# Attention scores on half of TensorE's rows: K unpadded, a triangle in two half-height matmuls, four items copied by ScalarE

### Which function is being tuned?

```python
xn = _layernorm(x, axis=-1)
Q = jnp.einsum('bse,ned->nbsd', xn, WQ)
K = jnp.einsum('bse,ned->nbsd', xn, WK)
scores = jnp.einsum('nbsd,nbSd->nbsS', K, Q) / jnp.sqrt(jnp.float32(d))   # d = 64
scores = jnp.triu(scores)
scores = jnp.where(scores == 0, jnp.finfo(jnp.float32).min, scores)
attn = jax.nn.softmax(scores, axis=-1)
inp_down = jnp.einsum('bse,ned->nbsd', xn, WV_down)
v_down = jnp.einsum('nbss,nbsd->nbsd', attn, inp_down)
V = jnp.einsum('nbsd,nde->nbse', v_down, WV_up)
s = xn + jnp.mean(V, axis=0)
...
# mixture: top 2 of 16 experts by softmax(xn @ gate_w.T), weights renormalised
out = sum over the two experts of weight * (silu(xn @ gate.T) * (xn @ up.T)) @ down.T
x = x + s * silu(out)
```

### Which lines change?

K is kept once, in `kT`, head 0 on partitions 0 to 63 and head 1 on 64 to 127. A score matmul takes the 64 partitions of its head from `kT` and `qT`. The triangle is two matmuls of 64 partitions, the identity and triangle as before and a second pair, `swapped_ident` and `swapped_tri`, which writes the rows of the other half. ScalarE copies K in one instruction instead of two, and copies items 3, 5, 7 and 9 instead of 3 and 7. Two buffers of the experts' stage move out of `kz`. The order of the items, the slots and the waits of each item are as before.

```diff
--- before.py
+++ after.py
@@ -66,7 +66,7 @@
 ITEM = items()
 
 
-COPIED = [3, 7]
+COPIED = [3, 5, 7, 9]
 
 
 def width(i):
@@ -137,6 +137,8 @@
         ident = sb("ident", [P, P])
         ident_bf = sb("ident_bf", [P, P], BF16)
         tri_bf = sb("tri_bf", [P, P], BF16)
+        swapped_ident = sb("swapped_ident", [P, P], BF16)
+        swapped_tri = sb("swapped_tri", [P, P], BF16)
         earlier_bf = sb("earlier_bf", [P, P], BF16)
         ones_bf = sb("ones_bf", [P, P], BF16)
         zero_row = sb("zero_row", [P, EMB])
@@ -160,7 +162,8 @@
         wq_sb = sb("wq_sb", [P, P])
         wk_sb = sb("wk_sb", [P, P])
         qT = sb("qT", [P, SETS, SEQ])
-        kz = sb("kz", [P, SETS, 2, SEQ])
+        kT = sb("kT", [P, SETS, SEQ])
+        gate_buf = sb("gate_buf", [P, 2, WAYS, INNER])
         copied_sc = sb("copied_sc", [P, RING, SEQ], BF16)
         zero_mark = sb("zero_mark", [P, 4, SEQ], BF16)
         masked = sb("masked", [P, MASKED, SEQ])
@@ -178,10 +181,9 @@
             return flat[:, start:end].rearrange(f"p ({names}) -> p {names}", **{f"b{k}": n for k, n in enumerate(shape)}), end
 
 
-        xgT, end = within(kz, 0, WAYS, P)
-        hT, end = within(kz, end, WAYS, P)
-        th, end = within(kz, end, WAYS, INNER)
-        yv, end = within(kz, end, WAYS, INNER)
+        xgT, end = within(kT, 0, WAYS, P)
+        hT, end = within(kT, end, WAYS, P)
+        th, yv = gate_buf[:, 0, :, :], gate_buf[:, 1, :, :]
         yo, end = within(qT, 0, WAYS, EMB)
 
         sq = prod[:, :, :].rearrange("p (a t) e -> p a t e", a=2)
@@ -219,9 +221,9 @@
         x_in = [sem(f"x_in{c}") for c in range(4)]
         gw_in, moe_w_in, val_w_in, qk_w_in = sem("gw_in"), sem("moe_w_in"), sem("val_w_in"), sem("qk_w_in")
         out_done = [sem(f"out_done{r}") for r in range(RING)]
-        consts, zeros, zero_row_set, list_zero, hm_zero = sem("consts"), sem("zeros"), sem("zero_row_set"), sem("list_zero"), sem("hm_zero")
-
-        dve_step, pool_step = sem("dve_step"), sem("pool_step")
+        consts, zero_row_set, list_zero, hm_zero = sem("consts"), sem("zero_row_set"), sem("list_zero"), sem("hm_zero")
+
+        triangles, dve_step, pool_step = sem("triangles"), sem("dve_step"), sem("pool_step")
         centred, squared, var_ready, std_ready = sem("centred"), sem("squared"), sem("var_ready"), sem("std_ready")
         xn_ready, xnT_ps, xnT_ready = sem("xn_ready"), sem("xnT_ps"), sem("xnT_ready")
         logits_ready, logits_in = sem("logits_ready"), sem("logits_in")
@@ -356,16 +358,19 @@
             step(nc.gpsimd.memset(tri_bf[:, :], 0.0))
             nc.gpsimd.affine_select(out=tri_bf[:, :], in_=tri_bf[:, :], compare_op=ALU.is_ge, fill=NEG,
                                     base=0, pattern=[[1, P]], channel_multiplier=-1).then_inc(consts, 1)
+            step(nc.gpsimd.memset(swapped_ident[:, :], 0.0))
+            step(nc.gpsimd.memset(swapped_tri[:, :], 0.0))
+            for h in range(2):
+                half, base = slice(h * HDIM, (h + 1) * HDIM), (1 - h) * HDIM
+                nc.gpsimd.affine_select(out=swapped_ident[half, :], in_=swapped_ident[half, :], compare_op=ALU.not_equal, fill=1.0,
+                                        base=base, pattern=[[-1, P]], channel_multiplier=1).then_inc(triangles, 1)
+                nc.gpsimd.affine_select(out=swapped_tri[half, :], in_=swapped_tri[half, :], compare_op=ALU.is_ge, fill=NEG,
+                                        base=-base, pattern=[[1, P]], channel_multiplier=-1).then_inc(triangles, 1)
+                pool.wait_ge(triangles, 2 * (h + 1))
             nc.gpsimd.memset(eps_t[:, :], EPS).then_inc(consts, 1)
             nc.gpsimd.iota(iota_e[:, :], pattern=[[1, EXPERTS]], base=0, channel_multiplier=0,
                            allow_small_or_imprecise_dtypes=True).then_inc(consts, 1)
             nc.gpsimd.memset(zero_row[:, :], 0.0).then_inc(zero_row_set, 1)
-
-            pool.wait_ge(zero_row_set, 1)
-            for h in range(2):
-                other = slice((1 - h) * HDIM, (2 - h) * HDIM)
-                nc.gpsimd.memset(kz[other, :, h, :], 0.0).then_inc(zeros, 1)
-                pool.wait_ge(zeros, h + 1)
 
             nc.gpsimd.iota(iota_tile[:, :], pattern=[[1, FLOW + TURN]], base=-GATE_UP, channel_multiplier=0,
                            allow_small_or_imprecise_dtypes=True).then_inc(consts, 1)
@@ -534,13 +539,7 @@
 
                 act.wait_ge(proj_ready, 2 * u + k + 1)
                 src = ps[:, 2 * r * BANK:(2 * r + 2) * BANK]
-                if k == 0:
-                    ins = nc.scalar.activation(qT[:, s, :], src, ACT.Copy)
-                else:
-                    for h in range(2):
-                        d = slice(h * HDIM, (h + 1) * HDIM)
-                        ins = nc.scalar.activation(kz[d, s, h, :], src[d, :], ACT.Copy)
-                ins.then_inc(qk_ready, 1)
+                nc.scalar.activation((qT, kT)[k][:, s, :], src, ACT.Copy).then_inc(qk_ready, 1)
 
 
             def square(c):
@@ -713,12 +712,14 @@
 
 
                 at = slot * 2 * BANK + off
-                nc.tensor.matmul(ps[:, at + lo:at + hi], kz[:, s, h, P * i:P * (i + 1)], qT[:, s, P * i + lo:P * i + hi],
+                d = slice(h * HDIM, (h + 1) * HDIM)
+                nc.tensor.matmul(ps[:, at + lo:at + hi], kT[d, s, P * i:P * (i + 1)], qT[d, s, P * i + lo:P * i + hi],
                                  start=True, stop=lo > 0)
 
-            def triangle(slot, off):
-                at = slot * 2 * BANK + off
-                return nc.tensor.matmul(ps[:, at:at + P], ident_bf[:, :], tri_bf[:, :], start=False, stop=True)
+            def triangle(slot, h, off):
+                at, d = slot * 2 * BANK + off, slice(h * HDIM, (h + 1) * HDIM)
+                nc.tensor.matmul(ps[:, at:at + P], ident_bf[d, :], tri_bf[d, :], start=False, stop=False)
+                return nc.tensor.matmul(ps[:, at:at + P], swapped_ident[d, :], swapped_tri[d, :], start=False, stop=True)
 
             def wait_slot(u, at, last):
 
@@ -760,11 +761,11 @@
                             for lo, hi in ((0, min(BANK, width(i))), (BANK, width(i))):
                                 if lo < hi:
                                     scores(slot, h, s, i, off, lo, hi)
-                            ins = triangle(slot, off)
+                            ins = triangle(slot, h, off)
                         ins.then_inc(scores_ready, 1)
 
             pe.wait_ge(consts, 2)
-            pe.wait_ge(zeros, 2)
+            pe.wait_ge(triangles, 4)
             attn_body(0, True, False)
             with pe.Fori(1, PAIRS - 1) as hp:
                 attn_body(hp, False, False)
```

### Where does the old version spend its time?

One profiled execution on the slowest core, in us unless ns is written; L12 is line 12 of the kernel. 1 busy time (PEld: TensorE's weight loads), 2 busy tenths in 40 slices (PEclk: granted clock), 3 DMA queues, 4 the chain that ended last, 5 costly groups with the idle time before them and its releaser, 6 DMA issues.

```text
span 1031.0 us, 16768 instructions
## 1 busy us (share of the span) xinstructions
PE 928.1 (90%) x3778; PEld 533.3 (52%) x3779; DVE 852.2 (83%) x1941; ACT 662.5 (64%) x1511; POOL 205.4 (20%) x394
## 2 busy tenths in 40 slices
PE   3998899998999999899999999999994888899998
PEld 2643444444444444444444444444443677577777
DVE  7499989998998999899899989989994767466665
ACT  2386677877878777777777768777774556222222
POOL 2000024500222221112222110000000200455553
PEclk9899899999999999999999999999996999899999
DMA  9311111111122211111222111121113444111111
GB/s 323 111 42 41 47 41 42 42 47 42 52 77 78 54 54 57 52 52 57 96 54 57 57 52 41 46 73 52 43 42 93 116 111 110 46 46 43 46 46 39
DMA packets 119898, 67.45 MB, mean 65 GB/s; under 512 B 72224, under 2 KB 113184, under 8 KB 115488
## 3 DMA queue, kind: packets, MB, share of 16 engines
q1 hardware_dynamic: 104224, 53.24, 17.9%
q0 software_dynamic: 4096, 8.40, 3.0%
q10 hardware_dynamic: 11520, 5.25, 1.8%
HBM read 16.52 MB, written 50.33 MB: 65 GB/s over the span
## 4 chain that ended last, share of the span: by engine, by line
PE 63%; issue 12%; DVE 6%; ACT 5%; DMA 1%; DVEq 1%; POOL 0%; ACTq 0%; SPq 0%; POOLq 0%
PE ps L716 33%; PE ps L671 8%; PE ps L836 6%; PE ps L822 5%; PE ps L782 4%; DVE masked L962 3%; PE ps L829 3%; ACT kz L542 2%; ACT ex L598 2%; PE ps L793 2%; PE ps L721 2%; DVE zero_mark L951 1%; PE ps L777 1%; PE ps L788 1%; DVE nmax L962 1%
## 5 line engine op out<-in xcount | busy, mean ns | idle before, releaser
L716 PE MATMUL ps<-qT,kz 128*128 128x512 f32 (+3 forms) x1536 | 573.9, 509 | 47.3 <-DVE nmax L962 31.5
L598 ACT ACTIVATE ex<-masked,nmax 128x512 f32<-128x512 f32 (+7 forms) x512 | 392.3, 768 | 30.2 <-DVE nmax L962 16.4
L716 PEld LDWEIGHTS ps<-qT,kz 128*128 128x128 f32 x1536 | 257.5, 191 | 295.4 <-issue 201.2
L962 DVE CUSTOM_DVE_ANT_0 masked<-ps,zero_mark 128x512 f32<-128x512 f32 (+7 forms) x512 | 370.5, 751 | 7.8 <-DVE zero_mark L951 7.8
L951 DVE TENSOR_SCALAR zero_mark<-ps 128x1024 bf16<-128x1024 f32 (+3 forms) x320 | 299.7, 953 | 56.6 <-PE ps L721 53.3
L450 POOL COPY all_nmax<-nmax 128x16 f32 (+1 forms) x32 | 6.6, 207 | 613.8 <-ACT ex L598 613.8
L721 PE MATMUL ps<-tri_bf,ident_bf 128*128 128x128 bf16 x512 | 112.2, 219 | 0.0
L585 ACT ACTIVATE copied_sc<-ps 128x896 bf16<-128x896 f32 x64 | 51.9, 811 | 88.8 <-PE ps L721 88.8
L542 ACT ACTIVATE kz<-ps 64x1024 f32<-64x1024 f32 x64 | 65.2, 1018 | 58.4 <-PE ps L671 58.1
L598 ACT ACTIVATION_READ_ACCUMULATOR ex<-masked,nmax 128x1 f32 x512 | 96.2, 188 | 0.0
L659 ACT ACTIVATE ex<-ps 128x1024 f32<-128x1024 f32 x32 | 32.8, 1024 | 98.7 <-PE ps L829 98.7
(11 more groups left out here) (114 smaller groups left out, 726.8 us busy)
## 6 DMA issues: line engine op xcount, KB each, us to landing
exps_dram<-ex SPq DMA_DIRECT2D x32, 1024.0 KB, 3.9
routed_dram<-zero_row SPq DMA_DIRECT2D x1, 5120.0 KB, 25.8
xg<-routed_dram SPq DMA_DIRECT2D x80, 64.0 KB, 1.9
expert_out_dram<-qT ACTq DMA_DIRECT2D x80, 64.0 KB, 1.6
x_sb<-x_dram SPq DMA_DIRECT2D x4, 512.0 KB, 5.8
out_dram<-prod SPq DMA_DIRECT2D x32, 64.0 KB, 1.6
gate_up_sb<-gate_up_dram SPq DMA_DIRECT2D x1, 1536.0 KB, 7.4
down_sb<-down_dram SPq DMA_DIRECT2D x1, 1024.0 KB, 9.5
```

The costliest lines, as they stand in the source:

```text
L598: ins = nc.scalar.activation(ex[:, s, h * SEQ + P * i:(h + 1) * SEQ], masked[:, n % MASKED, off:off + width(i)], ACT.Exp, bias=nmax[:, s, ...
L716: nc.tensor.matmul(ps[:, at + lo:at + hi], kz[:, s, h, P * i:P * (i + 1)], qT[:, s, P * i + lo:P * i + hi], start=True, stop=lo > 0)
L962: ins = nc.vector.tensor_tensor_reduce(out=masked[:, n % MASKED, off:off + width(i)], in0=ps[:, slot * 2 * BANK + off:slot * 2 * BANK + of ...
```

### How long did it take before?

| | |
|---|---|
| median of 3 runs | 1028.77 us |
| the profiled execution | 1032.91 us, span 1031.0 us |
| mean granted TensorE clock of the span | 0.977 |
| TensorE (PE) busy | 928.1 us, 90% |
| weight loads (PEld) busy | 533.3 us, 52% |
| VectorE (DVE) busy | 852.2 us, 83% |
| ScalarE (ACT) busy | 662.5 us, 64% |
| GpSimd (POOL) busy | 205.4 us, 20% |
| from 250 to 350 us, in the attention: PE, DVE, ACT busy | 93.67, 91.11, 76.73 us of 100, clock 1.00 |

### What was predicted before the run?

TensorE was taken to set the attention's pace, VectorE following closely. From 1029 us: less 15 (K copy) and 20 (VectorE), plus 28 (triangles) and 10 (row changes), less 15 (overlap), gives 1017 us, range 965 to 1050.

### What happened to the run time?

The edit cost 1.9% of the run time.

The kernel takes 1062.11 us (median of 4 runs, 1047.31 to 1080.34) against 1028.54 us before (median of 4). The ratio is 1.0192 with a 95% interval of 1.0151 to 1.0234: slower by 1.9%, with an interval that reaches to both sides of 2%. The ratio leaves out the runs of 1073.89 and 1080.34 us, whose granted TensorE clock was lower still (0.844 and 0.837) than the 0.879 of the profiled one.

The account below looks back on a forecast made before the run.

Parts of the forecast that it names:

- Only the borders between items overlap, 15 us: Attention, TensorE: neighbouring items on different halves overlap only at their borders, winning back about half of the triangles' 28 us.
- 20 us won from VectorE's relief: Attention: two more marks read a bf16 copy, saving VectorE 35 us; about 20 of the 31.5 us wait won.
- K's second copy gone, 15 us: Attention: K copied once, not twice at 1.02 us, ends the scores' wait for that copy, near 15 us.
- The added triangles at 0.06 us each: Attention, TensorE: 512 added triangles at 0.06 us from start to start cost about 28 us; weight load exposed, about 50.
- Changes between whole and half rows, 10 us as a guess: Attention, TensorE: four changes in a unit, around Q and K, cost 10 us in all.
- The strongest way to slower: TensorE overlaps nothing, triangles cost nearly 0.22 us each: 1100 us; milder, weight load exposed: 1050; slower overall 0.31.

### Why was the prediction wrong?

The prediction was 1017 us (965 to 1050), with a chance of 0.31 for slower; the kernel takes 1062 us, and by the ratio it is 1.9% slower than before. The main cause is TensorE's granted clock. The change puts each head's scores on 64 of TensorE's 128 rows; in the attention (150 to 740 us) the clock fell from 1.00 to 0.88, with 203 us in the 31 units at the low one of its two levels (1.2 instead of 2.4 GHz). A unit (one pair of heads of one batch) of 20.6 us at full clock takes 23.6 us when 10 us of it are low.

- **What failed: every term of the sum was priced at the clock of before.** The prediction named no way in which the clock could move, so a term stood at nothing that took back about 64 us, by the estimate from the units; at the clock of before the change would have won about 47 us. With the scores and the triangle put back on all 128 rows and all else of the change kept, the kernel took 1026.6 us (ratio to before 0.9945) at a clock of 1.00; on half rows the ratio is 1.0192. So the half rows, with what goes along with them, cost 2.5%. Waits alone don't explain it: with both heads on the same half TensorE was busy 96% of the time in the attention, more than before the change, and still the clock was 0.77 and the kernel took 1269 us; with all 128 rows and score matmuls left out, TensorE was as idle as after the change, and the clock was 0.98 (1015.9 us). Among half rows, idle time makes it worse: with the score matmuls of one item issued twice the kernel did more and took 1036.7 us, ratio 1.0030, at a clock of 0.91. The Trainium skill, TensorE: Matmul & The Clock Gate, section "Why this matters for your kernels", names idle gaps between bursts as what drops the clock; with TensorE busy 96% of the time it fell to 0.77, which that rule doesn't lead one to expect, and the measurement decides.
- **"Only the borders between items overlap, 15 us": too small.** Items (blocks of scores) of up to 512 columns hold both heads, and their scores run side by side: 1.07 us instead of 1.51 for 384 columns of each head, 1.08 instead of 1.94 for 512. At full clock a unit fell from 22.3 to 20.6 us, of which 0.43 is the second copy of K that is gone (22.30 to 21.87 us) and 1.3 the half rows (21.87 to 20.56 us), near 42 us in 32 units at full clock. The prediction had the half rows as a loss: 28 us for triangles and 10 for changes of rows, less 15 of overlap.
- **"20 us won from VectorE's relief": nothing by itself.** With ScalarE's two further copies alone the kernel took 1037.1 us, ratio 1.0051, and an ordinary unit stayed at 22.30 us. VectorE had 5 us less work in 100, but the waits of score matmuls for its slots stayed (16.9 us in 400, before 16.5), and 4.4 us came in ahead of projections. Together with the half rows the copies were worth 1.7%: without them the changed kernel took 1070.1 us, ratio 1.0362, against 1.0192, and the clock differed too, 0.82 against 0.88.
- **"K's second copy gone, 15 us": right.** An ordinary unit fell by 0.43 us, about 13 us in 31, and the wait for the copy was gone. From the kernel with four copies alone (ratio 1.0051) to the one that also keeps K once, on all rows (0.9945), it is 1.1%, 11 us.
- **The added triangles at 0.06 us each: right** (0.05 us from start to start; 512 at 0.06 are 31 us, where the sum had 28). **Changes between whole and half rows, 10 us as a guess: too small.** From the triangle over the projection of K to the next score matmul TensorE takes 2.18 us instead of 1.83, so 0.35 us more; with two projections in a unit that is about 22 us in 32 units, as an estimate, were all of it on the path, which was not tried. The Trainium skill, TensorEngine Tiling (Array Packing), Key Properties, says that a change of tiling mode drains TensorE. The step from the triangle to the projection agrees: it takes 0.27 us instead of 0.06, and the triangle itself takes 0.23. On the way back to half rows the first score matmul starts 0.07 us ahead of the projection's modelled end, so no full drain is seen there.
- **The strongest way to slower** was a TensorE without any overlap, at 1050 or 1100 us. The time lies between the two, but by luck, as the mechanism is not this one: TensorE does overlap, and at full clock it is faster than before.

What stays open: whether the clock follows the rows in use, or something that goes with them, such as two half-height triangles in place of one or the changes between half and whole rows around each projection, was not told apart; the run on all rows put all of these back together. Nor is it shown why the clock of the changed kernel was 0.98 from 350 to 450 us and 0.76 from 550 to 650 us, in the same loop.

### What carries over to other kernels?

A change to matmuls on half of the rows can cost time: here the granted clock fell though TensorE was busy 96% of the time, when nothing ran on the other half. So read the clock row of a first run before such a change is priced, and look for the win where both halves are in use at once. Padding with zeros to 128 rows, which looks like waste, kept the clock at 1.00. And less work for the second engine won nothing here while TensorE had as much work as before; with half rows it was worth 1.7%.

### What did the runs show of the hardware?

- Score matmuls of 64 rows, back to back on one half, were granted 0.74 to 0.80 of the full clock in every stretch of the attention; 128-row matmuls with 14% idle time and waits up to 4.3 us, 0.98. The two kernels differ in their triangles and in the changes between half and whole rows too.
- More work made a kernel faster: the score matmuls of one item issued twice took the ratio from 1.0192 to 1.0030, at a clock of 0.91 instead of 0.88 between 150 and 740 us.
